# Small operands laid out at multiples of 256 bytes, and five products of zeros in the first pair's layers

## The diff under test

The row of `small` goes from 4085 columns (16340 bytes) to 4416 (17664 bytes), and each of the four pieces, and the part from which only the two columns are taken, begins at a multiple of 64 columns (256 bytes), in HBM and on chip. What the pieces hold stays as it was. And `keep_clock` is called at three more places, with 1, 1 and 3 products.

```diff
-def _columns(widths):
-    at = 0
+def _columns(widths, at=0):
     for name, width in widths:
         COLS[name] = (at, at + width)
         at += width
     return at
 
+def _next_piece(end):
+    return -(-end // PIECE_STEP) * PIECE_STEP
+
+PIECE_STEP = 64
...
 FOR_QUERIES = _columns(_FOR_QUERIES)
-FOR_BIAS = _columns(_FOR_QUERIES + _FOR_BIAS)
-FOR_SAMPLES = _columns(_FOR_QUERIES + _FOR_BIAS + _FOR_SAMPLES)
-LOADED = _columns(_FOR_QUERIES + _FOR_BIAS + _FOR_SAMPLES + _FOR_REST)
+BIAS_AT = _next_piece(FOR_QUERIES)
+FOR_BIAS = _columns(_FOR_BIAS, BIAS_AT)
+SAMPLES_AT = _next_piece(FOR_BIAS)
+FOR_SAMPLES = _columns(_FOR_SAMPLES, SAMPLES_AT)
+REST_AT = _next_piece(FOR_SAMPLES)
+LOADED = _columns(_FOR_REST, REST_AT)
-WIDTH = _columns(_FOR_QUERIES + _FOR_BIAS + _FOR_SAMPLES + _FOR_REST + _LEFT_OUT)
+WIDTH = PIECE_STEP * 69
+if _columns(_LEFT_OUT, _next_piece(LOADED)) > WIDTH:
+    raise ValueError("the row is too short")
...
                 sp.dma_start(cols[:, 0:FOR_QUERIES], small[:, 0:FOR_QUERIES]).then_inc(g.early, 16)
-                sp.dma_start(cols[:, FOR_QUERIES:FOR_BIAS], small[:, FOR_QUERIES:FOR_BIAS]).then_inc(g.for_bias, 16)
+                sp.dma_start(cols[:, BIAS_AT:FOR_BIAS], small[:, BIAS_AT:FOR_BIAS]).then_inc(g.for_bias, 16)
...
-                sp.dma_start(cols[:, FOR_BIAS:FOR_SAMPLES], small[:, FOR_BIAS:FOR_SAMPLES]).then_inc(g.for_samples, 16)
+                sp.dma_start(cols[:, SAMPLES_AT:FOR_SAMPLES], small[:, SAMPLES_AT:FOR_SAMPLES]).then_inc(g.for_samples, 16)
...
-                sp.dma_start(cols[:, FOR_SAMPLES:LOADED], small[:, FOR_SAMPLES:LOADED]).then_inc(g.late, 16)
+                sp.dma_start(cols[:, REST_AT:LOADED], small[:, REST_AT:LOADED]).then_inc(g.late, 16)
...
                 layer1(0)
+                keep_clock(1)
                 layer1(1)
                 layer2(0)
+                keep_clock(1)
                 layer1(2)
+                keep_clock(3)
                 samples()
```

## The program it belongs to

```python
x = x + deformable_attention(layernorm_channels(x))      # per 8x8 window, 8 groups
t = tokens(x)
t = t + soft_moe(layernorm_tokens(t))                     # 8 x 128 slots, hidden 1024

# inside deformable_attention, the part around the change:
q       = einsum('bgihw,goi->bgohw', xg, wq)
offsets = tanh(conv1x1(gelu(depthwise_conv6x6(q) + off_b1), off_w2)) * 4
kv      = grid_sample_bilinear(x, grid + offsets)         # "samples"
pos     = query_grid - sample_grid
bias    = sign(pos) * log1p(abs(pos))
bias    = relu(bias @ cpb_w1 + cpb_b1)                    # layer 1
bias    = relu(bias @ cpb_w2 + cpb_b2)                    # layer 2
bias    = bias @ cpb_w3 + cpb_b3                          # layer 3
attn    = softmax(q k^T + bias)
```

## Where the time went without the edit

| | before |
|---|---|
| time, median of 3 runs | 196.69 us (195.49 to 197.24) |
| profiled execution's own time | 198.98 us |
| its span, slowest core (core 4) | 197.2 us |
| spans of the eight cores | 192.7 to 197.2 us |
| TensorE busy on core 4 | 184.6 us, 94% |
| granted clock on core 4, 19 to 25 us and 25 to 35 us | 1.00 and 0.66 |
| granted clock on core 0, 17.6 to 23.6 us and 23.6 to 33.6 us | 1.00 and 1.00 |
| DMA traffic | 6.08 MB, mean 31 GB/s |

### One profiled run, no edit

How to read it: one execution, slowest core, us unless ns; L and a number is a source line. 1 busy time by engine, 2 the same in 40 slices (tenths; PEclk the granted TensorE clock), 3 DMA queues, 4 the chain that set the end, 5 groups by cost and what they waited for, 6 DMA issues and landing times.

```text
span 197.2 us, 3035 instructions; the slowest of 8 cores (192.7 to 197.2 us)
## 1 busy us (share of the span) xinstructions
PE 184.6 (94%) x1142; PEld 149.4 (76%) x1142; DVE 93.0 (47%) x198; ACT 95.1 (48%) x184; POOL 72.2 (37%) x72
## 2 busy tenths in 40 slices
PE   6698699999598989999999999999999999999994
PEld 5556265354266868998998899899889988998994
DVE  1557742466815984377084358252630522230360
ACT  3079846588545696455313547936420430412230
POOL 2212848900670005446183202250520672362600
PEclk9999966999999999999999999999999999999999
DMA  5898100000006000000000000000000000000001
GB/s 116 202 282 222 56 3 2 0 2 0 3 3 210 3 0 0 0 5 0 0 0 0 5 2 0 0 3 0 0 30 0 27 0 3 0 0 0 3 0 53
DMA packets 4350, 6.08 MB, mean 31 GB/s; under 512 B 496, under 2 KB 3696, under 8 KB 4336
## 3 DMA queue, kind: packets, MB, share of 16 engines
q1 hardware_dynamic: 4336, 5.89, 10.9%
HBM read 5.37 MB, written 0.52 MB: 30 GB/s over the span
## 4 chain that ended last, share of the span: by engine, by line
PE 82%; DVE 6%; DMA 4%; issue 3%; ACT 3%; SPq 0%; ACTq 0%
PE bank L1277 37%; PE banks L1277 26%; DMA small_operands<-small 4%; PE banks L1404 3%; PE bank L1509 2%; PE bank L1500 2%; PE bank L1418 2%; PE bank L1490 2%; PE bank L1340 1%; PE banks L1388 1%; PE bank L1288 1%; DVE slot_embT_lo L781 1%; PE bank L1354 1%; DVE h L605 1%; PE banks L1303 1%
## 5 line engine op out<-in xcount | busy, mean ns | idle before, releaser
L345 POOL TENSOR_TENSOR hidden_lo<-h_f,hidden_hi 128x512 fp32r<-128x512 f32 x32 | 43.5, 1361 | 80.8 <-DVE hidden_hi L758 80.8
L1094 ACT ACTIVATE h_f<-bank,col_rec 128x512 f32<-128x512 f32 x32 | 21.8, 688 | 32.4 <-PE bank L1277 25.3
L1277 PE MATMUL banks<-comb_hi,hidden_hi 128*128 128x256 f32 x128 | 36.6, 286 | 0.0
L1277 PE MATMUL banks<-comb_lo,hidden_hi 128*128 128x256 f32 x128 | 36.2, 283 | 0.0
L1277 PE MATMUL banks<-comb_hi,hidden_lo 128*128 128x256 f32 x128 | 36.2, 283 | 0.0
L758 DVE CAST hidden_hi<-h_f 128x512 fp32r<-128x512 f32 x32 | 17.2, 537 | 35.3 <-ACT h_f L1094 19.5
L1277 PE MATMUL bank<-z_hi,disp_hi 128*128 128x512 f32 x64 | 26.1, 408 | 0.5 <-issue 0.5
L1277 PE MATMUL bank<-z_lo,disp_hi 128*128 128x512 f32 x64 | 25.2, 393 | 0.0
L1277 PE MATMUL bank<-z_hi,disp_lo 128*128 128x512 f32 x64 | 25.1, 393 | 0.0
L1277 PEld LDWEIGHTS banks<-comb_hi,hidden_lo 128*128 128x128 f32 x128 | 24.5, 191 | 0.3
L1277 PEld LDWEIGHTS banks<-comb_hi,hidden_hi 128*128 128x128 f32 x128 | 24.5, 191 | 0.3
(11 more groups left out here) (181 smaller groups left out, 348.3 us busy)
## 6 DMA issues: line engine op xcount, KB each, us to landing
w_in<-w SPq DMA_DIRECT2D x2, 1024.0 KB, 10.7
logits<-slot_embeds SPq DMA_DIRECT2D x1, 1024.0 KB, 14.5
small_operands<-small SPq DMA_DIRECT2D x1, 539.5 KB, 8.2
small_operands<-small SPq DMA_DIRECT2D x1, 521.5 KB, 8.6
xs<-x SPq DMA_DIRECT2D x2, 256.0 KB, 4.0
out<-xs SPq DMA_DIRECT2D x4, 128.0 KB, 1.7
small_operands<-small SPq DMA_DIRECT2D x1, 385.0 KB, 15.0
small_operands<-small SPq DMA_DIRECT2D x1, 212.5 KB, 7.2
```

Source lines behind the costliest of these rows:

```text
L345: pool.tensor_tensor(lo, h_f[:, i % 2], hi.bitcast(F32), ALU.subtract).then_inc(g.h_lo_ready, 1)
L1094: act.activation(h_f[:, i % 2], ring_bank("up", p, i)[:], ACT.Gelu, scale=col_rec[:, p, i // 2:i // 2 + 1])\
L1277: last = pe.matmul(ps, stationary[u], moving[v], start=first and i == 0 and j == 0, stop=final and i == len(steps) - 1 and j == len(TERMS) ...
```

## Timing with the edit

New time over old: 0.9915, so faster.

The changed kernel takes 195.31 us (median of 15 executions), against 197.04 us for the kernel before, timed beside it. The ratio is 0.9915, with a 95% interval from 0.9887 to 0.9944: about 0.85% faster.

What follows compares the result with a forecast made beforehand. The slowest core, set apart by its lower clock, was taken as the bound: 197.2 less 3.1 gives 194.1 us, plus 1.8 outside the span 195.9, less 0.7 for the layout 195.2 us, between 193.4 and 197.2.

Steps and rivals of the forecast that it cites:

- The cost of the zeros: TensorE's waits in layer one and ahead of the samples: five added products of zeros cost 0 to 0.4 us on the path.
- TensorE is then nearly without a gap before 25 us: TensorE before 25 us: the zeros fill its waits of 0.92 and 0.80 us, so most cores were expected to keep the clock.
- the largest term, 3.1 us: Cores 4 and 6 from 25 us on: the loss to the lower clock, 3.1 us, goes away.
- A granted clock of about 0.66 for 10 us: TensorE on cores 4 and 6 from 25 us, before the change: works without waiting at this clock; core 0 keeps full clock.
- The layout, put at 0.7 us: First landing of the small operands on the late core: earlier by up to 1.4 us, half counted, 0.7 us.
- The way to the other side: Clock fall moved into a later TensorE-bound stage, zeros delaying the path 0.4 us: 198.7 us; slower by over 1% given 0.10.

## Review

### Why the prediction was right, and where its sum was off

**The outcome.** Forecast were 195.2 us, with nearly even chances for "within 1%" and "faster by over 1%"; measured were 195.31 us and a ratio of 0.9915. The main cause is the one that was named. Five products of zeros keep TensorE busy in its gaps between 20 and 25 us, and no core drops to the lower clock afterwards. In 21 of 23 executions of the kernel before at least one core dropped ("fell" below; 35 of 184 cores in all). With the five products added and the old layout kept (the zeros alone) none of 96 cores did, and the median went from 196.78 to 195.93 us. With the new layout and without the products (the layout alone) 18 of 96 fell, the same share as before.

**The cost of the zeros, put at 0 to 0.4 us on the path.** Right, and it is 0: on core 1, whose first piece landed as late after the change as before, the sampling products start at 24.04 us against 24.03, and the cores that keep the clock have the same mean span with the zeros as without them (193.36 and 193.34 us). TensorE is not in the chain there; ScalarE and VectorE make the sampling weights meanwhile.

**"TensorE is then nearly without a gap before 25 us."** Not quite: 0.68 us stays ahead of the second pair of banks of layer one, where one product was put into a wait of 0.92 us. It doesn't matter. With the new layout and only the three products ahead of the samples, no core of 80 fell; with only the two single ones, 4 of 96. The kernel before had 44 of 248 on the same chip, so either part does most of it, and which gap decides stays open.

**The lower clock, "the largest term, 3.1 us".** This term was mis-sized, if it is read as the gain of the median. 3.1 us is what the worst core lost in the one profiled execution. Cores that kept the clock took 193.34 us in the mean, those with a mean clock of 0.991 took 194.71 (1.4 us more), those with 0.982 took 196.34 (3.0 us more), and the first kind of fall is more frequent, 27 cores against 8. In the median execution the slowest core went from 195.0 to 194.1 us with the zeros alone: 0.9 us. The forecast began at the profiled execution (197.2 us), took off 3.1 and so landed near the same 195.9 us that the zeros alone did reach. As a step from one execution to its repaired twin the term was right; as a gain of the median it was more than three times too large. The sum started from one of the longer executions (198.98 us, against a median of 196.69), and that made up for it.

**"A granted clock of about 0.66 for 10 us."** 0.66 was a mean. Core 4 was on 0.50, the lower of two levels, for some 6 to 7 us, and on the full clock for the rest.

**The layout, put at 0.7 us, half of the 1.4 us between the landings of the first piece on two cores.** The size is a little high, and the alignment is not the reason. With the zeros in place it brings 0.4 us side by side on one chip (195.54 us with rows of 16340 bytes, 195.16 with 17664), and 0.6 us between the zeros alone (195.93) and the whole change (195.31), which were timed apart. With the layout alone the cores that keep the clock took 192.87 us against 193.34. The prediction said that no row prices the alignment and counted half all the same; that this came near is luck. Rows of 17652 bytes, nearly all starting off the multiples of 256, took 195.13 us, as fast as aligned ones on the same chip (195.10). What counts is the length of the row. With the five products in place it took 196.37 us at 16384 bytes, aligned, 195.54 at 16340 and 195.16 at 17664, all three on one chip. The first piece landed after 6.8 to 7.6 us on the latest core in the profiled executions with rows of 16340 or 16384 bytes, and after 5.9 to 6.5 us in all seven with rows of 17652 or 17664 bytes.

**The way to the other side** was a clock that falls in a later stage instead. It did not happen: all cores of the profiled execution after are at 0.999 or 1.000 over the whole span, and in the other executions compared no core is under 0.998. Before the change the clock fell on core 4 behind waits of 0.92, 0.19 and 0.80 us, with no longer one in the 5 us ahead. The Trainium skill's page "TensorE: Matmul & The Clock Gate" ("A second HAM failure mode: psum-queue depth-cycling") tells of a kernel whose clock swings between its levels because TensorE pauses briefly and often between groups of matmuls. The trace before agrees, in that short waits alone came ahead of the fall.

**What stays open.** The experiments show that rows of 17652 or 17664 bytes give a shorter time than rows of 16340 or 16384 and, in the profiled executions, an earlier latest landing; they don't show where in the memory system the time goes. A longer row also makes the array longer, and where it lies in memory was not varied alone. The Trainium skill's page "DMA: Bandwidth & Descriptors" ("Latency and other measured facts") reports copies that get slower as the row pitch (the distance between the starts of two rows) grows in powers of two, from 207 GB/s at 512 KiB to 103 at 4 MiB, and infers, unverified, that the streams meet in the same channels. Rows of 16384 bytes, the slowest here, would fit in with that at a much smaller pitch, but no run here looked at channels. The Trainium skill's same page ("How a descriptor splits into AXI transactions") has a transfer that doesn't start at a multiple of 256 bytes pay with additional beats. No cost of that kind can be seen here: 195.13 us unaligned against 195.10 us with aligned rows.

### What to carry to other kernels

Look at the granted clock of every core and of several executions before costing a stage: a relay of engines in which TensorE waits several times for less than a microsecond can lose its clock in the dense stage behind, on a core or two of eight, and the slowest core sets the time. A few products into a bank nobody reads, put just ahead of the waits, cost nothing as long as the chain runs over other engines; filling one of the waits (here three products in the last, of 0.80 us) may be enough. Size such a gain by how often and how deep cores fall over many executions, not by the worst core of one trace. And where all cores load a table with long rows at the start, try another row length (here 17664 bytes in place of 16340 gave 0.4 us) before aligning its pieces.

### What the runs showed of the hardware

- The clock fell behind the gaps, not in them: before the change TensorE was 62% busy from 20 to 25 us on core 4, fully busy from then on, and its granted clock went to 0.50 at about 26.3 us; it came back near 33 us.
- Two cores with starts equal within 0.04 us and the same waits can differ in this: core 0 fell at 24.8 us with the new layout and no added products, while core 0 of the kernel before kept 1.00.
- Cores that fell ended 1.4 us (mean clock 0.991) or 3.0 us (0.982) after those that kept the clock, in the mean of 23 executions of the kernel before; no later stage gave it back.
- A piece of 212.5 KB that each of the eight cores loads at its start landed on the latest core after 7.6 us with rows of 16384 bytes and after 6.5 us with rows of 17664 bytes, in one profiled execution of each; the time of the kernel was 1.2 us apart.
